# Moving work between VectorE, ScalarE and GpSimd in a fused token tower with a gated 16-expert layer

## The chip, the cores and the metric

The kernel runs on one core of one Trainium2 chip. The metric is the device time of one launch in microseconds (us). The unchanged kernel takes 697.65 us, the median of 3 runs (697.27 to 698.06).

## What is computed

The input is 16 spectrograms of 128x512 values, all of it float32. Each goes through a small tower of 1024 tokens of 64 channels:

```python
h = patches @ W.T + b + pos                       # 8x8 patches -> 64 channels
n = layernorm(h)                                  # first normalisation
k, v = ln_per_head(n), ln_per_head(n)             # 8 heads of 8 channels, two weights and biases
h = h + (n @ blockdiag(k.T @ v / N) + n)          # linear attention, no softmax
x = layernorm(h)                                  # second normalisation
top2 of (x @ gate_w + gate_b); w = softmax(top2)  # gate weights of 16 experts
moe = sum over the two experts of w * (relu(x @ w1[e] + b1[e]) @ w2[e] + b2[e])
h = h + layernorm(x + moe) * gamma + beta         # third normalisation
```

## The kernel before

Five engines run programs of their own, written out by hand and tied together by semaphores; each engine works strictly in the order of its program. The outer loop (`pipeline`, L256) has one step s per batch of 1024 tokens, and the batches overlap: in step s the experts of batch s run while batch s+3 is embedded, batch s+2 goes through attention and the second normalisation, batch s+1 gets its gate weights and batches s-1 and s-2 are finished.

**The expert layer.** All 16 experts are computed for all tokens and weighed by a gate that is zero for 14 of them. The hidden layer has 16 chunks of 128 rows (8 units of each expert) for two tiles of 512 tokens, so 32 slots in a step; slot q is chunk q // 2 of tile q % 2. The step has 4 rounds, and a round has a burst of 8 slots. `hidden` (L896) on TensorE writes a slot into one of 5 PSUM buffers (`ps`). A slot is then gated in one of two ways:

- on VectorE by one instruction, max(ps, -b1) * gate (L717); relu(x + b) is max(x, -b) + b, and the missing b goes through the output weights as a bias (`out_bias`, L738)
- on ScalarE and GpSimd by two: ScalarE does relu(ps + b1) into `rl` (L479), GpSimd multiplies it by the gate (L350)

Before the change even slots are VectorE's and odd slots GpSimd's (`on_pool`, L62), four each in a burst. `combine` (L909) multiplies the gated slots `hg` by the second weights one round later. `hidden` waits until the slot five before it has been read out of its PSUM buffer (L899 to L902): slot 5 of a burst waits for slot 0 of the same burst.

**The order within a round.** TensorE: the burst's 8 `hidden`, one or two small jobs of other batches, the 4 `combine` of the round before, more small jobs. VectorE (L763): a few instructions that empty PSUM, the burst's gates, then the small jobs. ScalarE (L486) and GpSimd (L357): the burst first, then small jobs. The small jobs that the change touches are these.

- Round 2, batch s+2: `attention` on TensorE (L860), `scale_attention` on ScalarE (L413, eight activations from PSUM that multiply by the first normalisation's 1/std), `add_attention` on GpSimd (L317, gives `h2`).
- Round 2, batch s+1, all on VectorE: `gate_sum`, `first_weight`, `second_weight`, `weigh_marks`, `sum_gates` (L684 to L706). They end in `gates`, which ScalarE spreads (`spread_gates`, L434) and TensorE turns in round 3 (`turn_gates`, L883).
- Round 3, batch s+2: `statistics` and `aggregate` on VectorE (L616 to L629), `root_again` on ScalarE (L422), `scale_again` and `normalise_again` on VectorE (L631 to L643, eight instructions (h2 - mean) * rstd), then for batch s+3 `token_squares` (L567), which needs `center_tokens` of GpSimd (L310) and `square_tokens` of ScalarE (L389).
- Batch s-2: `times_gamma` on GpSimd in round 2 and `add_residual` in round 3 (L333, L339); SyncE stores the result (L282).

Of the kernel before, what the change touches and what calls it, by code (L numbers as in the profile page):

```python
# [31 lines left out]
ALU = mybir.AluOpType  # L32
# [28 lines left out]

def on_pool(g):  # L62
    return g % TILES == 1


def pool_gated(g):

    return (g + 1) // TILES


def dve_gated(g):
    return g // TILES + 1
# [6 lines left out]
def tower(nc, patches, tok_w, pos, vectors, kv_weight, kv_bias, per_row, w1, w2, b2, fixed, out):  # L79
    with ExitStack() as ctx:  # L80
# [3 lines left out]
        def sem(name):  # L84
# [27 lines left out]
        wbs = sb("wbs", [P, C])  # L112
        b2f = sb("b2f", [P, C])
        b2m = sb("b2m", [P, 1])
        b2c = sb("b2c", [P, C])
        b2x = sb("b2x", [P, C])
        epsc = sb("epsc", [P, 1])
# [30 lines left out]
        std2 = sb("std2", [P, T])  # L148
        rstd2 = sb("rstd2", [P, T])
        xn = [sb(f"xn{i}", [P, T * C]) for i in range(3)]  # L150
# [45 lines left out]
        loaded, stored = sem("loaded"), sem("stored")  # L196
# [13 lines left out]
        std2_ready, rstd2_ready, xn_ready, hb_ready = (  # L210
            sem(x) for x in ("std2_ready", "rstd2_ready", "xn_ready", "hb_ready"))
# [44 lines left out]
        def pipeline(eng, step):  # L256
            for s in range(-3, B + 2):
                step(s, s % 2)
# [4 lines left out]
        def _(sp):  # L263
# [23 lines left out]
            def step(s, par):  # L287
# [4 lines left out]
                if has(s - 2):  # L292
                    store(s - 2)
# [5 lines left out]
        def _(pool):  # L299
# [4 lines left out]
            nc.gpsimd.memset(epsc[:, :], EPS).then_inc(ones_ready, 1)  # L304
            pool.wait_ge(zero_ready, 3)
# [16 lines left out]
            def exp_gap(k):  # L322
                pool.wait_ge(gap_ready, k + 1)
                wait(pool, wt2_ready, k)
                nc.gpsimd.tensor_tensor(egap[:, :], euler[:, :], gap[:, :], ALU.pow).then_inc(egap_ready, 1)  # L325

# [26 lines left out]
            def gate_burst(s, par, r):  # L353
                for q in range(r * BURST + 1, (r + 1) * BURST, TILES):
                    gate_chunk(s, par, q)

            def step(s, par):  # L357
                for r in range(ROUNDS):
                    if has(s):
                        gate_burst(s, par, r)  # L360
                    if r == 0 and has(s + 1):
# [15 lines left out]
        def _(act):  # L377
# [35 lines left out]
            def scale_attention(k, par):  # L413
                act.wait_ge(attended, k + 1)
                act.wait_ge(rstd1_ready, k + 1)
                wait(act, h2_ready, k)
                for t in range(T):
                    last = nc.scalar.activation(osc[:, block_of(t)], pa[:, block_of(t)], ACT.Copy,  # L418
# [612 lines left out]
```

## Time and profile before

| | us |
|---|---|
| median of 3 runs | 697.65 |
| the profiled execution, own time | 698.41 |
| its span, first to last instruction | 696.2 |
| busy in it: TensorE matmul / weight load | 642.0 / 304.0 |
| busy in it: VectorE / ScalarE / GpSimd | 508.6 / 362.3 / 451.4 |

Times in the profile are us from the start of the span unless they are marked ns. PE is TensorE, PEld its weight loads, DVE VectorE, ACT ScalarE, POOL GpSimd, SP SyncE. A float32 matmul appears as two records, so a burst's 8 `hidden` are 16 records of L906. The end of a matmul is modelled, and records of matmuls in flight overlap, so that a busy TensorE need not be a full one: the start of the next thing on it tells more. L12 is line 12 of the kernel before.

### The profile page before, as it was taken

Reading aid. Unit: us, or ns where it says so; the run is one execution under the profiler, and the core shown is the slowest. Engines: PE = TensorE matmul, PEld = TensorE weight load, DVE = VectorE, ACT = ScalarE, POOL = GpSimd, SP = SyncE. Lnnn points to the kernel's source line nnn. Section 1 sums busy time; section 2 is a strip of 40 time slices with the busy share of each in tenths; the row PEclk is TensorE's granted clock in tenths of the full one; section 3 lists DMA queues with packets and bytes.
Section 4 is the critical chain, followed back from the end, with each engine's and each line's share of the span. In section 5 each row is a group of like instructions: output and inputs, shape, how many; then the busy total and the mean of one; then the engine's idle time right before and its main releaser. Section 6 shows DMA issues by size and latency. Waiting matters only on the chain.

```text
span 696.2 us, 10865 instructions
## 1 busy us (share of the span) xinstructions
PE 642.0 (92%) x3136; PEld 304.0 (44%) x3136; DVE 508.6 (73%) x1499; ACT 362.3 (52%) x978; POOL 451.4 (65%) x364
## 2 busy tenths in 40 slices
PE   2468999999999999999999999999999999999991
PEld 1354445354444435444443535444453544444340
DVE  3776776969787896968788695978779696767330
ACT  1223453555564655556365655546475555645535
POOL 2224676658666775776678576766767586777672
PEclk9757999999999999999999999999999999999997
DMA  4000000000001010000001000000000000000000
GB/s 168 16 16 0 16 1 0 1 2 0 31 2 32 0 32 1 20 12 1 31 1 32 1 31 1 2 30 1 32 1 31 1 2 16 0 16 1 16 9 38
DMA packets 5868, 11.22 MB, mean 16 GB/s; under 512 B 1041, under 2 KB 1330, under 8 KB 5682
## 3 DMA queue, kind: packets, MB, share of 16 engines
q1 hardware_dynamic: 5426, 10.24, 4.3%
q8 instruction: 26, 0.43, 0.3%
q14 instruction: 32, 0.26, 0.1%
q10 hardware_dynamic: 288, 0.25, 0.1%
q0 software_dynamic: 96, 0.04, 0.0%
HBM read 6.33 MB, written 4.19 MB: 15 GB/s over the span
## 4 chain that ended last, share of the span: by engine, by line
PE 61%; DVE 25%; issue 10%; POOL 2%; ACT 1%; DMA 1%; POOLq 0%; DVEq 0%; ACTq 0%
PE ps L906 26%; PE py L917 20%; DVE xn L641 5%; DVE hg L717 5%; PE pa L846 3%; PE pm L830 2%; PE pm L879 2%; DVE gates L706 2%; PE py L924 2%; DVE halves L620 2%; DVE wt L694 1%; PE pm L873 1%; PE pm L839 1%; DVE hsum L541 1%; DVE stats L628 1%
## 5 line engine op out<-in xcount | busy, mean ns | idle before, releaser
L350 POOL TENSOR_TENSOR hg<-rl,gt 128x512 f32<-128x512 f32 x256 | 319.7, 1281 | 186.6 <-ACT rl L479 186.5
L906 PE MATMUL ps<-xs,w1f 64*128 64x512 f32 x1024 | 277.6, 616 | 6.0 <-DVE hg L717 6.0
L479 ACT ACTIVATE rl<-ps,b1s 128x512 f32<-128x512 f32 x256 | 174.6, 688 | 160.2 <-PE ps L906 160.1
L917 PE MATMUL py<-hg,w2s 128*64 128x512 f32 x1024 | 236.3, 598 | 0.0
L717 DVE SCALAR_TENSOR_TENSOR hg<-ps,nb,gt 128x512 f32<-128x512 f32 x256 | 185.5, 748 | 47.0 <-PE ps L906 35.1
L906 PEld LDWEIGHTS ps<-xs,w1f 64*128 64x128 f32 x1024 | 119.3, 188 | 141.9 <-issue 99.1
L917 PEld LDWEIGHTS py<-hg,w2s 128*64 128x64 f32 x1024 | 67.9, 136 | 121.1 <-issue 115.1
L641 DVE TENSOR_SCALAR xn<-h,stats,rstd 128x64 f32<-128x64 f32 x128 | 57.0, 517 | 0.6
L418 ACT ACTIVATE osc<-pa,rstd 128x64 f32<-128x64 f32 x128 | 28.1, 330 | 21.3 <-PE pa L864 21.3
L602 DVE COPY maug<-pa 65x65 f32<-65x65 f32 x16 | 3.6, 223 | 47.1 <-PE pa L846 47.1
L320 POOL TENSOR_TENSOR h<-osc,h 128x512 f32<-128x512 f32 x16 | 20.4, 1272 | 25.9 <-ACT osc L418 25.9
L469 ACT ACTIVATE yn<-yc,rstd 128x64 f32<-128x64 f32 x128 | 32.5, 337 | 4.9 <-DVE rstd L757 4.9
L450 ACT ACTIVATE yt<-py 128x512 f32<-128x512 f32 x16 | 9.6, 598 | 46.9 <-PE py L917 46.9
L325 POOL TENSOR_TENSOR egap<-fixed_sb,gap 128x8 f32<-128x8 f32 x16 | 26.5, 1657 | 10.3 <-DVE gap L662 10.3
L455 ACT ACTIVATE sq<-yc 128x64 f32<-128x64 f32 x128 | 30.9, 249 | 0.9 <-DVE yc L753 0.9
L437 ACT ACTIVATE spread<-gates 128x1024 f32<-128x1024 f32 x16 | 17.0, 1061 | 26.0 <-DVE gates L706 26.0
L846 PE MATMUL pa<-naug 128*65 128x65 f32 x256 | 20.8, 242 | 8.6 <-DVE naug L594 8.6
L336 POOL TENSOR_TENSOR yg<-yn,vectors_sb 128x512 f32<-128x512 f32 x16 | 21.1, 1317 | 11.0 <-ACT yn L469 11.0
L830 PE MATMUL pm<-wt,xin 128*128 128x128 f32 x128 | 20.6, 311 | 6.7 <-DMA wt<-in_tok_w 6.7
L330 POOL TENSOR_TENSOR hb<-h,vectors_sb 128x512 f32<-128x512 f32 x16 | 26.1, 1633 | 0.0
L455 ACT ACTIVATION_READ_ACCUMULATOR sq<-yc 128x1 f32 x128 | 24.9, 195 | 0.0
L392 ACT ACTIVATE sqt<-hcen 128x512 f32<-128x512 f32 x16 | 10.1, 630 | 26.7 <-POOL hcen L314 26.7
(93 smaller groups left out, 664.2 us busy)
## 6 DMA issues: line engine op xcount, KB each, us to landing
xin<-in_patches SPq DMA_DIRECT2D x16, 256.0 KB, 2.6
out<-res SPq DMA_DIRECT2D x16, 256.0 KB, 2.0
w1f<-in_w SPq DMA_DIRECT2D x1, 1024.0 KB, 5.4
w2f<-in_w SPq DMA_DIRECT2D x1, 512.0 KB, 6.2
posb<-in_pos SPq DMA_DIRECT2D x1, 256.0 KB, 3.8
fixed_sb<-in_fixed ACTq DMA_DIRECT2D x1, 140.0 KB
vectors_sb<-in_vectors ACTq DMA_DIRECT2D x1, 104.0 KB, 4.4
wt<-in_tok_w POOLq DMA_DIRECT2D x2, 16.0 KB, 4.6
```

Source lines behind the costliest of these rows:

```text
L325: nc.gpsimd.tensor_tensor(egap[:, :], euler[:, :], gap[:, :], ALU.pow).then_inc(egap_ready, 1)
L350: nc.gpsimd.tensor_tensor(hg[g % GRING][:, :], rl[n % RRING][:, :], gt[par][:, tile_of(q)], ALU.mult).then_inc(gated_pool, 1)
L418: last = nc.scalar.activation(osc[:, block_of(t)], pa[:, block_of(t)], ACT.Copy, scale=rstd1[par][:, t:t + 1])
L455: last = nc.scalar.activation(sq3[:, block_of(t)], yc[:, block_of(t)], ACT.Square, accum_out=ss3[:, t:t + 1])
L469: last = nc.scalar.activation(yn[:, block_of(t)], yc[:, block_of(t)], ACT.Copy, scale=rstd3[:, t:t + 1])
L479: nc.scalar.activation(rl[n % RRING][:, :], ps[g % SRING][:, :], ACT.Relu, bias=b1s[:, c:c + 1]).then_inc(relu_done, 1)
L641: last = nc.vector.tensor_scalar(xn[k % 3][:, block_of(t)], h2[:, block_of(t)], stats2[:, t, 0:1], rstd2[:, t:t + 1], ALU.subtract, ALU.mult)
L717: nc.vector.scalar_tensor_tensor(hg[g % GRING][:, :], ps[g % SRING][:, :], nb1[:, c:c + 1], gt[par][:, tile_of(q)], ALU.max, ALU.mult).the ...
L830: last = nc.tensor.matmul(pm[:, j * P:(j + 1) * P], xin[par][:, j * P:(j + 1) * P], wt[:, :], start=True, stop=True)
L846: last = nc.tensor.matmul(pa[0:C + 1, 0:C + 1], naug[:, t, :], naug[:, t, :], start=(t == 0), stop=(t == T - 1))
L906: nc.tensor.matmul(ps[g % SRING][:, :], w1f[rows, c * P:(c + 1) * P], xs[par][rows, :], start=True, stop=True).then_inc(s_done, 1)
L917: last = nc.tensor.matmul(py[tile * C:(tile + 1) * C, :], w2s[:, c * C:(c + 1) * C], hg[(g + tile) % GRING][:, :], start=c == 0, stop=c == ...
```

## The change

- `POOL_SLOTS = (1, 3, 5)`: of a burst's eight slots ScalarE and GpSimd take three, VectorE five (0, 2, 4, 6, 7). The counters that other engines wait for follow. Since slot 7 belongs to tile 1, that tile gets a bias of its own (`b2y`), built once from a second sum in `out_bias`.
- The attention scaling moves from ScalarE (eight activations) to VectorE (one multiply).
- The gate weights move from VectorE to GpSimd: gate sum, second weight, the two weighed marks and their sum. The one reciprocal stays on VectorE.
- The second normalisation moves from VectorE to ScalarE as scale * h2 + shift, with shift = -mean * rstd made by GpSimd (`shift_again`) from a negated mean that ScalarE makes. Statistics move to the end of VectorE's round 2, `root_again` ahead of ScalarE's burst in round 3, `scale_again` into VectorE's burst of round 3, and the normalisation itself behind ScalarE's burst of round 3.
- `times_gamma` moves one round later, `add_residual` into round 0 of the next step, and the store one step later; the loop gets one more step.

```diff
+POOL_SLOTS = (1, 3, 5)
 def on_pool(g):
-    return g % TILES == 1
+    return g % BURST in POOL_SLOTS
...
# SyncE
-                if has(s - 2):
-                    store(s - 2)
+                if has(s - 3):
+                    store(s - 3)
...
# GpSimd
+            def gate_sum(k):
+                pool.wait_ge(egap_ready, k + 1)
+                wait(pool, wt1_ready, k)
+                nc.gpsimd.tensor_tensor(gden[:, :], egap[:, :], one8[:, :], ALU.add).then_inc(gden_ready, 1)
+            def weigh_experts(k):
+                pool.wait_ge(wt1_ready, k + 1)
+                pool.wait_ge(hits_ready, k + 1)
+                wait(pool, spread_ready, k)
+                nc.gpsimd.tensor_tensor(wt2[:, :], egap[:, :], wt1[:, :], ALU.mult).then_inc(wt2_ready, 1)
+                nc.gpsimd.tensor_tensor(experts(gat1), experts(hit1), per_block(wt1, NE),
+                                        ALU.mult).then_inc(gats_ready, 1)
+                pool.wait_ge(wt2_ready, k + 1)
+                nc.gpsimd.tensor_tensor(experts(gat2), experts(hit2), per_block(wt2, NE),
+                                        ALU.mult).then_inc(gats_ready, 1)
+                pool.wait_ge(gats_ready, 2 * k + 2)
+                nc.gpsimd.tensor_tensor(gates[:, :], gat1[:, :], gat2[:, :], ALU.add).then_inc(gates_ready, 1)
+            def shift_again(k):
+                pool.wait_ge(rstd2_ready, k + 1)
+                pool.wait_ge(nmean2_ready, k + 1)
+                wait(pool, xn_ready, k)
+                nc.gpsimd.tensor_tensor(shift2[:, :], nmean2[:, :], rstd2[:, :],
+                                        ALU.mult).then_inc(shift2_ready, 1)
...
+                for n in POOL_SLOTS:
+                    gate_chunk(s, par, r * BURST + n)
+                    if r == 3 and n == POOL_SLOTS[0] and has(s + 2):
+                        shift_again(s + 2)
...
+                    if r == 0 and has(s - 3):
+                        add_residual(s - 3)
                     if r == 0 and has(s + 1):
                         add_beta(s + 1)
                     if r == 1 and has(s + 1):
                         exp_gap(s + 1)
+                        gate_sum(s + 1)
                     if r == 2 and has(s + 2):
                         add_attention(s + 2, par)
-                    if r == 2 and has(s - 2):
-                        times_gamma(s - 2)
+                    if r == 2 and has(s + 1):
+                        weigh_experts(s + 1)
                     if r == 3 and has(s + 3):
                         center_tokens(s + 3, 1 - par)
                     if r == 3 and has(s - 2):
-                        add_residual(s - 2)
+                        times_gamma(s - 2)
...
# ScalarE
+                nc.scalar.activation(nmean2[:, :], stats2[:, :, 0], ACT.Copy,
+                                     scale=-1.0).then_inc(nmean2_ready, 1)
+            def normalise_again(k):
+                act.wait_ge(shift2_ready, k + 1)
...
+                for t in range(T):
+                    last = nc.scalar.activation(xn[k % 3][:, block_of(t)], h2[:, block_of(t)], ACT.Identity,
+                                                bias=shift2[:, t:t + 1], scale=rstd2[:, t:t + 1])
...
+                    if r == 3 and has(s + 2):
+                        root_again(s + 2)
                     if has(s):
                         relu_burst(s, r)
...
-                    if r == 2 and has(s + 2):
-                        scale_attention(s + 2, par)
+                    if r == 2 and has(s + 3):
+                        square_heads(s + 3)
                     if r == 2 and has(s + 1):
                         spread_gates(s + 1)
...
+                    if r == 3 and has(s + 2):
+                        normalise_again(s + 2)
                     if r == 3 and has(s + 1):
                         copy_gates(s + 1, 1 - par, 0)
                         copy_gates(s + 1, 1 - par, 1)
...
# VectorE
+            def scale_attention(k, par):
+                dve.wait_ge(attended, k + 1)
+                wait(dve, h2_ready, k)
+                nc.vector.tensor_tensor(blocks(osc), blocks(pa), per_block(rstd1[par]),
+                                        ALU.mult).then_inc(osc_ready, 1)
...
+                nc.vector.tensor_reduce(wbt[:, :], wb[:, :].rearrange("p (r m c) -> p c r m", r=ROUNDS, c=C)
+                                        [:, :, :, BURST // TILES - 1], AX_X, ALU.add).then_inc(bias_summed, 1)
...
+                for n in range(BURST):
+                    if n not in POOL_SLOTS:
+                        gate_chunk(s, par, r * BURST + n)
+                    if r == 3 and n == 2 and has(s + 2):
+                        scale_again(s + 2)
...
+                    if r == 2 and has(s + 2):
+                        scale_attention(s + 2, par)
                     if r == 2 and has(s + 1):
-                        gate_sum(s + 1)
                         first_weight(s + 1)
-                        second_weight(s + 1)
-                        weigh_marks(s + 1)
-                        sum_gates(s + 1)
...
-                    if r == 3 and has(s + 2):
+                    if r == 2 and has(s + 2):
                         statistics(s + 2, 0)
                         statistics(s + 2, 1)
                         aggregate(s + 2)
                     if r == 3 and has(s + 3):
                         head_squares(s + 3)
-                    if r == 3 and has(s + 2):
-                        scale_again(s + 2)
-                        normalise_again(s + 2)
-                    if r == 3 and has(s + 3):
                         token_squares(s + 3)
...
# TensorE
-                pe.wait_ge(gated_dve, dve_gated(g))
+                pe.wait_ge(gated_dve, dve_gated(g + 1))
                 pe.wait_ge(gated_pool, pool_gated(g + 1))
...
-                    for tile in range(TILES):
-                        last = nc.tensor.matmul(py[tile * C:(tile + 1) * C, :], (b2x, b2c)[tile][:, :],
+                    for tile in range(TILES):
+                        last = nc.tensor.matmul(py[tile * C:(tile + 1) * C, :], (b2x, b2y)[tile][:, :],
```

## Rows read from the trace of the kernel before

**Rows 1.** The page, busy time of TensorE and VectorE, share of the span, instructions.

```profile
PE 642.0 (92%) x3136; PEld 304.0 (44%) x3136; DVE 508.6 (73%) x1499; ACT 362.3 (52%) x978; POOL 451.4 (65%) x364
```

**Rows 2.** The chain that ended last, one period: start, duration, what.

```profile
344.52 3.88 PE ps L906 x16
...
358.52 0.75 DVE hg L717
...
375.60 0.75 DVE hg L717
...
376.40 1.98 PE ps L906 x6
```

**Rows 3.** The timeline of TensorE, same period: start, duration, engine, line, operation.

```profile
359.15 1.06 PE L864 MATMUL pa<-am,ht 128*128 128x128 f32 x8
...
363.72 2.84 PE L906 MATMUL ps<-xs,w1f 64*128 64x512 f32 x10
...
368.62 0.66 PE L892 MATMUL pm<-fixed_sb,spread 128*128 128x128 f32 x4
...
373.23 2.84 PE L906 MATMUL ps<-xs,w1f 64*128 64x512 f32 x10
...
378.31 0.66 PE L873 MATMUL pm<-fixed_sb,xn 128*128 128x128 f32 x4
```

**Rows 4.** The timeline of TensorE, the same burst of the first and last like period.

```profile
173.13 2.84 PE L906 MATMUL ps<-xs,w1f 64*128 64x512 f32 x10
...
573.38 2.84 PE L906 MATMUL ps<-xs,w1f 64*128 64x512 f32 x10
```

**Rows 5.** The timeline of VectorE, same period.

```profile
345.61 3.33 DVE L717 SCALAR_TENSOR_TENSOR hg<-ps,nb,gt 128x512 f32<-128x512 f32 x4 [0.64 <-PE ps L906]
...
359.62 0.90 DVE L694 TENSOR_TENSOR wt<-egap,wt 128x8 f32<-128x8 f32 x1
...
362.11 1.37 DVE L706 TENSOR_TENSOR gates<-gat 128x128 f32<-128x128 f32 x1
363.41 0.67 DVE L541 TENSOR_REDUCE hsum<-h 128x64 f32<-128x512 f32 x1
...
365.92 2.75 DVE L717 SCALAR_TENSOR_TENSOR hg<-ps,nb,gt 128x512 f32<-128x512 f32 x4
368.58 1.10 DVE L620 BATCH_NORM_STATS2 halves<-h 128x6 f32<-128x64 f32 x8
...
370.84 0.20 DVE L634 RECIPROCAL rstd<-std 128x8 f32<-128x8 f32 x1
371.08 4.01 DVE L641 TENSOR_SCALAR xn<-h,stats,rstd 128x64 f32<-128x64 f32 x8
```

**Rows 6.** The timeline of GpSimd, same period.

```profile
356.75 4.98 POOL L350 TENSOR_TENSOR hg<-rl,gt 128x512 f32<-128x512 f32 x4 [3.75 <-ACT rl L479]
362.07 1.27 POOL L320 TENSOR_TENSOR h<-osc,h 128x512 f32<-128x512 f32 x1 [0.34 <-ACT osc L418]
```

**Rows 7.** Groups of instructions with shapes kept apart: line, engine, operation, tiles, xcount | busy us, mean ns.

```profile
L479 ACT ACTIVATE rl<-ps,b1s 128x512 f32<-128x512 f32 x256 | 174.6, 688 | 160.2 <-PE ps L906 160.1
...
L469 ACT ACTIVATE yn<-yc,rstd 128x64 f32<-128x64 f32 x128 | 32.5, 337 | 4.9 <-DVE rstd L757 4.9
...
L325 POOL TENSOR_TENSOR egap<-fixed_sb,gap 128x8 f32<-128x8 f32 x16 | 26.5, 1657 | 10.3 <-DVE gap L662 10.3
...
L437 ACT ACTIVATE spread<-gates 128x1024 f32<-128x1024 f32 x16 | 17.0, 1061 | 26.0 <-DVE gates L706 26.0
...
L753 DVE TENSOR_TENSOR yc<-pm,xn 128x512 f32<-128x512 f32 x16 | 10.9, 684 | 2.3 <-ACT yn L469 2.2
...
L444 ACT ACTIVATE gt<-pm 128x512 f32<-128x512 f32 x16 | 9.5, 593 | 0.7 <-PE pm L892 0.7
...
L300 POOL MEMSET wt<- 128x128 f32 x1 | 0.2, 205 | 0.3 <-POOLq L1020 0.3
```

**Rows 8.** The timeline of VectorE in the start of the pipeline.

```profile
47.74 0.29 DVE L706 TENSOR_TENSOR gates<-gat 128x128 f32<-128x128 f32 x1
```

More of the change, by code:

```diff
@@ L57 @@
 EPS = 1e-5
+POOL_SLOTS = (1, 3, 5)
 def on_pool(g):
-    return g % TILES == 1
+    return g % BURST in POOL_SLOTS
 def pool_gated(g):
-    return (g + 1) // TILES
+    return g // BURST * len(POOL_SLOTS) + sum(x <= g % BURST for x in POOL_SLOTS)
 def dve_gated(g):
-    return g // TILES + 1
+    return g + 1 - pool_gated(g)
 def has(batch):
@@ L256, in pipeline @@
         def pipeline(eng, step):
-            for s in range(-3, B + 2):
+            for s in range(-3, B + 3):
                 step(s, s % 2)
@@ L360, in step @@
                         gate_burst(s, par, r)
+                    elif r == 3 and has(s + 2):
+                        shift_again(s + 2)
+                    if r == 0 and has(s - 3):
+                        add_residual(s - 3)
                     if r == 0 and has(s + 1):
@@ L411, in copy_t @@
                 nc.scalar.activation(tm[:, :], pa[0:C + 1, 128:128 + C], ACT.Copy).then_inc(t_copied, 1)
[L413 to L418, printed above, removed]
-                                                scale=rstd1[par][:, t:t + 1])
-                last.then_inc(osc_ready, 1)
             def root_again(k):
@@ L482, in relu_burst @@
             def relu_burst(s, r):
-                for q in range(r * BURST + 1, (r + 1) * BURST, TILES):
-                    relu(s, q)
+                for n in POOL_SLOTS:
+                    relu(s, r * BURST + n)
             def step(s, par):
                 for r in range(ROUNDS):
+                    if r == 3 and has(s + 2):
+                        root_again(s + 2)
                     if has(s):
@@ L624, in aggregate @@
                 dve.wait_ge(halves_ready, 2 * k + 2)
-                wait(dve, xn_ready, k)
+                wait(dve, nmean2_ready, k)
                 wait(dve, std2_ready, k)
@@ L634, in scale_again @@
                 nc.vector.reciprocal(rstd2[:, :], std2[:, :]).then_inc(rstd2_ready, 1)
-            def normalise_again(k):
-                dve.wait_ge(rstd2_ready, k + 1)
-                wait(dve, yc_ready, k - 2)
-                wait(dve, x_turned, k - 2)
-                for t in range(T):
-                    last = nc.vector.tensor_scalar(xn[k % 3][:, block_of(t)], h2[:, block_of(t)],
-                                                   stats2[:, t, 0:1], rstd2[:, t:t + 1], ALU.subtract, ALU.mult)
-                last.then_inc(xn_ready, 1)
             def experts(buf):
@@ L676, in mark_experts @@
                 dve.wait_ge(topf_ready, k + 1)
+                wait(dve, gates_ready, k)
                 for hit, n in ((hit1, 0), (hit2, 1)):
@@ L759, in gate_burst @@
             def gate_burst(s, par, r):
-                for q in range(r * BURST, (r + 1) * BURST, TILES):
-                    gate_chunk(s, par, q)
+                for n in range(BURST):
[3 more added lines that the diff above has]
+                        scale_again(s + 2)
             def step(s, par):
@@ L777, in step @@
                         gate_burst(s, par, r)
+                    elif r == 3 and has(s + 2):
+                        scale_again(s + 2)
                     if r == 0 and has(s + 2):
@@ L813, in step @@
                         head_squares(s + 3)
-                    if r == 3 and has(s + 2):
-                        scale_again(s + 2)
-                        normalise_again(s + 2)
-                    if r == 3 and has(s + 3):
                         token_squares(s + 3)
```

46 lines of the change are left out of this document (20 added, 26 removed).

## The prediction

> **What bounds the kernel now.** I read the busy shares first, then the chain that ended last, then the timelines of one period. The page has TensorE busy for 92% of the span and VectorE for 73% [rows 1], which looks like a kernel bound by matmuls. The chain says otherwise for part of every period: it runs on TensorE up to 358.52, then through VectorE's gating at 358.52 until that of 375.60, and returns to TensorE at 376.40 [rows 2]. So for some 17.9 of 40 us VectorE sets the pace. The period is (573.38 - 173.13) / 10 = 40.03 us, and between these two starts lie eleven such periods [rows 4].
>
> What that costs is read from the bursts of `hidden`. In round 1 a burst lasts 3.88 us [rows 2]; in round 3 it takes 363.72 to 368.62, 4.90 us; in round 0 of the next step 373.23 to 378.31, 5.08 us [rows 3]. So 1.02 and 1.20 us of each period are stalls that a free VectorE would not cause: slot 5 waits for VectorE to have gated slot 0. The reasons stand in VectorE's timeline: in round 3 the first gate starts at 365.92, behind round 2's jobs; in round 0 it starts at 375.60, behind the normalisation at 371.08 [rows 2, 5]. In round 1 the first gate starts 345.61 - 344.52 = 1.1 us after the burst [rows 2, 5]; unhindered it would start near 364.8 and 374.3. More than 1.02 + 1.20 us a period can't be won here, since the stall left in a burst of 3.88 us has the same waits after the change (slots 0 and 2 stay VectorE's, slot 1 ScalarE's).
>
> **The change part by part.**
>
> *Round 0's stall.* Behind round 3's gates VectorE loses `normalise_again`, 4.01 us [rows 5], and the reciprocal moves into the burst. It gains the gate of slot 7, 2.75 / 4 = 0.69 us [rows 5]. It still ends with `token_squares`, which waits for ScalarE, so what is late next is that chain. My schedule, on the clock of this period: ScalarE's relu of slot 1 ends at 366.9 (below); GpSimd gates it in 4.98 / 4 = 1.25 us [rows 6] and makes the shift, to 368.4; then slots 3 and 5, to 370.9, and the centring of tokens, at most the add's 1.27 [rows 6], say 1.1, to 372.0. ScalarE normalises from 368.4: eight activations like L469, 32.5 / 16 = 2.03 us, each with one per-partition operand more, for which I take the difference of L479 and L444, 688 - 593 = 95 ns [rows 7]. That is 2.8 us, to 371.2; two gate copies of 0.59 [rows 7] to 372.3, the square of as many columns, some 0.6, to 372.9. VectorE's sum over 512 columns, 0.67 as L541 [rows 5], ends at 373.6. Round 0's burst will start at about 372.9 and ask for the gate at 374.0. The chain fits with 0.4 us to spare, so I take the whole 1.20: 11 x 1.20 = 13.2 us off.
>
> *Round 3's stall.* From the last even gate of round 2 at 358.52 to the first of round 3 VectorE now needs 365.92 - 358.52 = 7.40 us. Removed are four of the five gate-weight jobs, which fill 359.3 to 363.4 but for a reciprocal of 0.2 [rows 5]. Added are slot 7's gate (0.69), the scaling, and the statistics, 370.84 - 368.58 = 2.26 less the head squares, a sum like L541 of some 0.6, that stay behind, so 1.7 [rows 5]. The scaling reads PSUM and one SBUF operand over 128x512, as `add_ffn` does in 684 ns [rows 7]; it can't start before attention ends at 359.15 + 1.06 = 360.2 [rows 3]. So: gates to 359.95, scaling 360.25 to 360.9, reciprocal to 361.1, the sums and centring that now start at 363.41 and end 0.6 (`add_ffn`) before the gate of 365.92, 1.9 us [rows 5], to 363.0, statistics to 364.7, `add_ffn` 0.6, first gate at 365.3. GpSimd's attention add of 1.27 us [rows 6] runs from 361.0 to 362.3, in time for the statistics.
>
> That is 0.6 better than 365.92, but some jobs wait for GpSimd. The sum of the gates took 0.29 us while the pipeline filled and GpSimd was idle [rows 8], and 1.37 beside GpSimd's add of 362.07 to 363.34, ending just behind it [rows 5, 6]; the tiny second weight took 0.90 beside the gating [rows 5, 6]. Centring the heads and its two small scalings stay on VectorE and now meet four more GpSimd instructions. The bounds are no wait, 0.6 us gained, and a wait for each new instruction, up to 0.9 us, hence 0.3 lost. I take the middle, 0.3 gained: 11 x 0.3 = 3.3 off, between 6.6 off and 3.3 on.
>
> By the Trainium skill ("SBUF — State Buffer", SBUF: two separate sides) VectorE and GpSimd hold a port pair for a whole instruction when VectorE reads two SBUF tensors, and the loser blocks. The trace agrees: 0.29 against 1.37 us. By this rule the upper wait would be the one to take, and this term about nothing.
>
> *ScalarE's relu in round 3.* It now stands behind `root_again`, which waits for VectorE's statistics and, on ScalarE, for the spreading of the gates, which waits for GpSimd. GpSimd's four instructions follow the add at 362.3. What one costs the trace doesn't show: below, a fill of 128 columns takes 0.205 us; above, the power over 8 columns takes 1.66 [rows 7]. Nearest in kind is the gating multiply, 1.25 us for 512 columns [rows 6]: a quarter is 0.31, and a fixed part on top makes some 0.45 for each of three, 0.2 for the 8-column one, 1.55 in all. With waits behind VectorE, up to 0.7, the gates are ready by 364.5, spread (1.06, [rows 7]) by 365.6, root and negated mean by 366.2, relu of slot 1 (0.69) by 366.9. TensorE needs it one slot pair, some 0.86 us, after slot 0's gate has ended at 366.4, so at 367.2. It costs nothing as long as this chain has its 0.3 us.
>
> The Trainium skill ("GPSIMD Engine Reference", 4.1 Engine selection and 3.1) speaks against this move: elementwise work with two inputs is about half as fast on GpSimd, 2.6 cycles an element. By it 128 columns take 0.28 us and a dispatch, an estimate that leaves the sum as it is.
>
> *Edits at nothing.* Fewer relus and GpSimd gates: 1.25 us a round off an engine that isn't late. GpSimd's gate sum lies behind the power in round 1, its shift behind slot 1. Slot 7 lengthens rounds 0 and 1 by 0.69 on VectorE; both end in waits for TensorE. Gamma, residual and store move into gaps of GpSimd; SyncE has the same loads and stores, now a load ahead of a store. In the last steps nothing else runs, so multiply, residual and store follow each other as before.
>
> *The start.* Here everything is serial. Two more VectorE instructions in `out_bias`, some 0.7 us; the gate weights now follow the attention add on GpSimd, up to 2 us later; ScalarE normalises before it copies the first gates; against it the scaling is about 1 us shorter. I take 1.5 us on, between 0 and 4.
>
> **Sum:** 13.2 + 3.3 - 1.5 = 15.0 us off. The profiled execution took 698.41 (span 696.2, 2.2 around it), so 683.4; it was 0.76 above the median, hence 682.7. I say **682.5**.
>
> **The rivals.**
>
> *Both stalls go.* VectorE's waits behind GpSimd cost nothing, and its round 2 is earlier than I laid out. 11 x 2.22 = 24.4 off and no loss at the start: 673. For: VectorE's busy time falls. Against: attention ends only at 360.2 and nearly 4 us of VectorE's jobs follow it.
>
> *Round 0 still waits, for another chain.* Relu, GpSimd's gate and shift, eight activations, two copies, square and sum have 0.4 us to spare. 1 us more in any of them puts half a stall back: 13.2 falls to 6.6, 689; all of it, 696.
>
> *Slower, by GpSimd's price.* If a GpSimd instruction of 128 columns costs what the 512 cost, 1.25, all four take 5.0 instead of 1.55. After 0.3 of slack, relu, burst and period end 3.1 later; with 1.5 gained otherwise that is 1.6 lost, 11 x 1.6 = 18, and 5 at the start: 721. It decides from 1.55 + 0.3 + 1.5 = 3.35 us for the four, 0.84 each. Against it: the fill of 128 columns at 0.205. For it: the power at 1.66.
>
> *The change buys nothing.* If the 92% were true and the stalls only moved into matmuls that overlap anyway, 697.6. Against: rounds 1 and 2 show the same burst in 3.88.
>
> **How the numbers follow.** My forecast 0.58, both stalls gone 0.14, round 0 waits 0.13, GpSimd's price 0.10, nothing 0.05. What a measurement tells from no change is about 0.2%, 1.4 us. Faster: 0.58 + 0.14 + 0.12 = 0.84; same: 0.05 and a hundredth of round 0's case, 0.06; slower 0.10. The range goes from the fast rival, 672, to past the half-returned stall, 692; the forecast's own bounds (677 to 688) lie inside.
>
> **What would show it.** Right: round 0's burst at 3.9 us, round 3's at 4.4 to 5.0, a period of 38.4 to 38.8; GpSimd's 128-column instructions near 0.45; the eight normalisations at 2.8 us. Wrong: round 0's burst still at 5, with the first gate behind `token_squares`; round 3's burst above 5, with slot 6 waiting for ScalarE behind `root_again`; a VectorE that waits over 1 us behind GpSimd in round 2; or the loss at the start above 4 us.

## The result, and the profile after

| | median, us | lowest to highest | ratio to before, 95% interval |
|---|---|---|---|
| before | 697.86 | 697.27 to 700.40 (4 runs) | |
| after | 676.89 | 675.29 to 678.60 (4 runs) | 0.9693 (0.9653 to 0.9734) |

The change is 3.1% faster; 676.9 lies inside the forecast's range and 5.6 us under its figure. The profiled execution of after took 675.29 (span 673.1) against 698.41 (span 696.2), 23.1 us less. Runs of one kernel differ by up to 4.5 us (e6: 670.87 to 675.39), so below the small steps are read from bursts in a trace and the ratios only confirm them.

The page of after: busy time by engine, and the shares of the chain that ended last by engine.

```profile
PE 621.1 (92%) x3136; PEld 306.5 (46%) x3136; DVE 447.0 (66%) x1373; ACT 333.1 (49%) x930; POOL 403.5 (60%) x397
...
PE 87%; issue 3%; POOL 1%; DVE 0%; POOLq 0%; ACT 0%
```

Against [rows 1] TensorE still shows 92%, as misleading as before, but VectorE has left the chain: in [rows 2] it carried whole stretches of a period, now it has 0%. (A stall inside a burst is still counted as TensorE's there, since the chain shows a burst as one piece.) A like period on TensorE, in the timeline (start, duration, engine, line, operation):

```profile
322.71 3.94 PE L936 MATMUL ps<-xs,w1f 64*128 64x512 f32 x16
326.59 0.66 PE L903 MATMUL pm<-fixed_sb,xn 128*128 128x128 f32 x4
...
352.02 4.32 PE L936 MATMUL ps<-xs,w1f 64*128 64x512 f32 x16
356.27 0.66 PE L922 MATMUL pm<-fixed_sb,spread 128*128 128x128 f32 x4
...
360.88 3.70 PE L936 MATMUL ps<-xs,w1f 64*128 64x512 f32 x15
```

A burst is again measured from its first row to the next kind of row. Round 0's burst takes 326.59 - 322.71 = 3.88 us where [rows 3] have 5.08; round 3's takes 356.27 - 352.02 = 4.25 where they have 4.90. The period is 360.88 - 322.71 = 38.17 instead of 40.03. VectorE's timeline behind attention and into round 0:

```profile
348.54 0.69 DVE L667 TENSOR_TENSOR osc<-pa,rstd 128x512 f32<-128x512 f32 x1 [0.32 <-PE pa L894]
...
350.69 0.68 DVE L606 TENSOR_TENSOR hc<-h,hmean 128x512 f32<-128x512 f32 x1
...
352.99 0.66 DVE L784 TENSOR_TENSOR yc<-pm,xn 128x512 f32<-128x512 f32 x1
353.56 1.40 DVE L744 SCALAR_TENSOR_TENSOR hg<-ps,nb,gt 128x512 f32<-128x512 f32 x2
...
360.39 0.69 DVE L618 TENSOR_REDUCE ss<-sqt 128x8 f32<-128x512 f32 x1 [2.63 <-ACT sqt L437]
362.04 2.47 DVE L744 SCALAR_TENSOR_TENSOR hg<-ps,nb,gt 128x512 f32<-128x512 f32 x3 [0.96 <-PE ps L936]
```

In round 3 the first gate starts at 353.56, 1.54 us after the burst and straight behind `add_ffn` (L784): VectorE still sets that stall. In round 0 it waits 0.96 us for TensorE, so VectorE is early there; in [rows 5] it came straight out of the normalisation. GpSimd beside it:

```profile
349.31 1.28 POOL L330 TENSOR_TENSOR h<-osc,h 128x512 f32<-128x512 f32 x1 [0.53 <-DVE osc L667]
...
350.71 0.93 POOL L350 TENSOR_TENSOR gat<-hit,wt 128x128 f32<-128x128 f32 x1
351.60 0.40 POOL L353 TENSOR_TENSOR gat<-hit,wt 128x128 f32<-128x128 f32 x1
352.07 0.46 POOL L356 TENSOR_TENSOR gates<-gat 128x128 f32<-128x128 f32 x1
```

**Where the 23.1 us come from**, burst by burst of the two traces. Eleven like bursts of each kind: round 0 gives 11 x 1.20 = 13.2, round 3 gives 11 x 0.66 = 7.2. The bursts of the first three steps, which the forecast left out, give another 3.4; 1.4 of that is the second burst (5.32 before, 3.88 after), which the last section shows to go with the clock and not with the change. The start costs 1.0 in these two traces (the second burst begins at 66.34 instead of 65.36). Together 22.8; of the other 0.3, some 0.2 are two slightly long bursts in the last steps of before.

### The profile page after: what moved, and what is told of

It reads as the page before. It is cut to its first block, busy times and chain, and to the rows that moved or that the text cites. A ratio compares the mean times of both kernels' runs of the same rounds, so it can differ in the third digit from the quotient of the medians.

```text
span 673.1 us, 10705 instructions
## 1 busy us (share of the span) xinstructions
PE 621.1 (92%) x3136; PEld 306.5 (46%) x3136; DVE 447.0 (66%) x1373; ACT 333.1 (49%) x930; POOL 403.5 (60%) x397
## 4 chain that ended last, share of the span: by engine, by line
PE 87%; issue 3%; POOL 1%; DVE 0%; POOLq 0%; ACT 0%
PE ps L936 37%; PE py L947 33%; PE pm L909 2%; PE pa L876 2%; PE py L954 2%; PE pa L894 2%; PE pm L860 2%; PE pm L922 1%; PE pm L963 1%; PE pm L869 1%; PE pm L903 1%; PE pa L922 1%; PE pa L887 1%; POOL yg L374 1%; POOL hg L388 0%
## 5 line engine op out<-in xcount | busy, mean ns | idle before, releaser
L388 POOL TENSOR_TENSOR hg<-rl,gt 128x512 f32<-128x512 f32 x192 | 240.1, 1276 | 199.1 <-ACT rl L527 199.1
L744 DVE SCALAR_TENSOR_TENSOR hg<-ps,nb,gt 128x512 f32<-128x512 f32 x320 | 232.4, 746 | 68.5 <-PE ps L936 51.2
L936 PE MATMUL ps<-xs,w1f 64*128 64x512 f32 x1024 | 259.6, 613 | 0.0
L527 ACT ACTIVATE rl<-ps,b1s 128x512 f32<-128x512 f32 x192 | 130.4, 686 | 136.8 <-PE ps L936 136.6
L936 PEld LDWEIGHTS ps<-xs,w1f 64*128 64x128 f32 x1024 | 124.6, 187 | 112.6 <-issue 101.6
L432 ACT ACTIVATE sq<-hc 128x512 f32<-128x512 f32 x16 | 10.1, 632 | 81.7 <-DVE hc L606 81.7
L472 ACT ACTIVATE xn<-h,shift,rstd 128x64 f32<-128x64 f32 x128 | 44.3, 434 | 1.1 <-POOL shift L362 1.1
L618 DVE TENSOR_REDUCE ss<-sqt 128x8 f32<-128x512 f32 x16 | 11.0, 686 | 41.5 <-ACT sqt L437 41.5
L368 POOL TENSOR_TENSOR hb<-h,vectors_sb 128x512 f32<-128x512 f32 x16 | 23.2, 1449 | 1.7
```

Source lines behind the costliest of these rows:

```text
L388: nc.gpsimd.tensor_tensor(hg[g % GRING][:, :], rl[n % RRING][:, :], gt[par][:, tile_of(q)], ALU.mult).then_inc(gated_pool, 1)
L472: last = nc.scalar.activation(xn[k % 3][:, block_of(t)], h2[:, block_of(t)], ACT.Identity, bias=shift2[:, t:t + 1], scale=rstd2[:, t:t + 1])
L527: nc.scalar.activation(rl[n % RRING][:, :], ps[g % SRING][:, :], ACT.Relu, bias=b1s[:, c:c + 1]).then_inc(relu_done, 1)
L744: nc.vector.scalar_tensor_tensor(hg[g % GRING][:, :], ps[g % SRING][:, :], nb1[:, c:c + 1], gt[par][:, tile_of(q)], ALU.max, ALU.mult).the ...
L936: nc.tensor.matmul(ps[g % SRING][:, :], w1f[rows, c * P:(c + 1) * P], xs[par][rows, :], start=True, stop=True).then_inc(s_done, 1)
```

## Experiments

All bursts and periods in one table (round 0 and round 3 in the steady state, before's round 3 as the mean of 4.90 to 4.92; rounds 1 and 2 took 3.88 in every kernel but the last two, where they hold a small job as round 0 does). "Late" is the time from the start of round 3's burst to VectorE's first gate in it.

| kernel | round 0 | late | round 3 | period | median, us | ratio, 95% interval |
|---|---|---|---|---|---|---|
| before | 5.08 | 2.20 | 4.91 | 40.03 | 696.3 to 698.4 | |
| after | 3.88 | 1.54 | 4.25 | 38.17 | 676.89 | 0.9693 (0.9653 to 0.9734) |
| e1: four slots | 3.88 | 2.47 | 5.18 | 39.09 | 689.99 | 0.9904 (0.9866 to 0.9942) |
| e2: weights on VectorE | 3.88 | 3.38 | 6.08 | 40.00 | 705.65 | 1.0137 (1.0102 to 1.0172) |
| e3: normalisation on VectorE | 3.94 | 1.54 | 4.25 | 38.22 | 677.57 | 0.9728 (0.9692 to 0.9763) |
| e4: scaling on ScalarE | 3.88 | 1.93 | 4.64 | 38.56 | 683.40 | 0.9809 (0.9778 to 0.9840) |
| e5: before, slots alone | 4.29 | 2.00 | 4.70 | 39.03 | 682.49 | 0.9792 (0.9771 to 0.9812) |
| e6: `add_ffn` in the burst | 3.88 | 1.16 | 3.88 | 37.79 | 673.31 | 0.9662 (0.9637 to 0.9688) |
| e7: relu first | 3.88 | 1.54 | 4.25 | 38.17 | 677.00 | 0.9717 (0.9696 to 0.9738) |
| e8: both | 3.88 | 1.16 | 3.88 | 37.80 | 673.15 | 0.9657 (0.9632 to 0.9682) |
| e9: before, short GpSimd gates | 3.88 | 1.16 | 3.88 | 37.79 | 675.28 | 0.9661 (0.9636 to 0.9686) |
| e10: small jobs behind slot 4 | 5.27 with its job | | 3.88 | 40.4 | 711.80 | 1.0190 (1.0169 to 1.0211) |
| e11: small jobs behind slot 3 | 4.42 with its job | | 3.88 | 37.96 | 675.70 | 0.9694 (0.9667 to 0.9720) |

Ratios are to runs of before on the same chip. One relation fits the column of round 3: burst = 3.88 + (late - 1.16), to 0.02 us in every row; round 0 of before obeys it too (373.23 to 375.60 is 2.37 late: 5.09 by it, 5.08 measured).

**The four parts of the change, one undone at a time.** Four slots each again, the rest as in after:

```diff
-POOL_SLOTS = (1, 3, 5)
+POOL_SLOTS = (1, 3, 5, 7)
-        (b2x, b2y)[tile][:, :],
+        (b2x, b2c)[tile][:, :],
```

> The changed kernel with the slots as before: four a burst for VectorE, four for ScalarE and GpSimd, everything else changed. Theory: the fifth VectorE slot pays for itself, since GpSimd and ScalarE have one job less in front of their small jobs. In round 3 GpSimd's centring comes 1.25 us later, so the square and token_squares do, which had about 0.9 us to spare before round 0's first gate; in round 2 the attention add comes 0.7 later, and with it the gates, root_again and the relu of slot 1. Round 3's burst 4.25 to 4.7, round 0's 3.88 to 4.2, together 0.4 to 1.0 us a period: 680 to 688 in all. Rival: VectorE was the only engine that mattered, and 0.69 us less on it a round makes round 3's burst shorter: 672 to 676.

The other three parts alone are worth 6.3 us (696.26 to 689.99). VectorE gates less than in after and yet comes 0.9 later. Its timeline and GpSimd's in round 2:

```profile
359.72 1.22 DVE L595 TENSOR_SCALAR hmean<-hsum 128x64 f32<-128x64 f32 x1
...
360.99 0.97 DVE L606 TENSOR_TENSOR hc<-h,hmean 128x512 f32<-128x512 f32 x1
...
364.15 1.40 DVE L744 SCALAR_TENSOR_TENSOR hg<-ps,nb,gt 128x512 f32<-128x512 f32 x2
```

```profile
354.70 4.96 POOL L388 TENSOR_TENSOR hg<-rl,gt 128x512 f32<-128x512 f32 x4 [3.48 <-ACT rl L527]
359.61 1.28 POOL L330 TENSOR_TENSOR h<-osc,h 128x512 f32<-128x512 f32 x1
```

GpSimd's fourth gate pushes the attention add to 359.61, and VectorE's `hmean` (starts 359.72, 1.22 us; in after 0.58, in e2, beside an idle GpSimd, 0.18) ends with that add at 360.9. `hc` beside the first `gat` takes 0.97 instead of 0.68. From the scaling on, these two make the whole difference to after: 0.64 + 0.29 = 0.93.

The gate weights back on VectorE, at the place they have in before:

```diff
-                    if r == 2 and has(s + 1):
-                        weigh_experts(s + 1)
+                        gate_sum(s + 1)
                         first_weight(s + 1)
+                        second_weight(s + 1)
+                        weigh_marks(s + 1)
+                        sum_gates(s + 1)
```

> The changed kernel with the gate weights (gate sum, second weight, weighed marks, their sum) back on VectorE in round 2. Theory: VectorE's way from round 2's last gate to round 3's first is what sets round 3's burst, and the weights lengthen it by 1.1 us of their own and up to 1.3 us of waiting behind GpSimd's attention add, about 2 us in all: round 3's burst 6.2 us instead of 4.25, a period 2 us longer, 695 to 701. Rival: what the change bought came from round 0 and the normalisation; the weights fit into VectorE's idle time: 677 to 681.

This is slower than before: round 3 goes to 6.08. On VectorE's timeline the weights take 367.58 to 369.88, 2.3 us, of which 1.02 is the tiny second weight that ends with GpSimd's add (367.75 to 369.02):

```profile
368.02 1.02 DVE L737 TENSOR_TENSOR wt<-egap,wt 128x8 f32<-128x8 f32 x1
...
369.88 0.68 DVE L586 TENSOR_REDUCE hsum<-h 128x64 f32<-128x512 f32 x1
```

So once scaling and statistics stand in VectorE's round 2, the weights have no room there. The normalisation back on VectorE (statistics stay in round 2):

```diff
+                for t in range(T):
+                    last = nc.vector.tensor_scalar(xn[k % 3][:, block_of(t)], h2[:, block_of(t)],
+                                                   stats2[:, t, 0:1], rstd2[:, t:t + 1], ALU.subtract, ALU.mult)
```

> The changed kernel with the normalisation itself back on VectorE, behind the head squares of round 3 (no shift on GpSimd, no negated mean). Statistics, root and reciprocal stay where the change put them. Theory: round 0's stall went because statistics, reciprocal and normalisation together (some 6 us) left the end of VectorE's round 3; with the normalisation back, 4 us beside GpSimd's work, round 0's first gate comes about 0.4 us late: round 0's burst 4.2 to 4.4 instead of 3.88, 678 to 683. Rival: the normalisation alone was the stall, and all 1.20 us of it come back: 688 to 692.

It costs 0.05 us a period. VectorE's timeline in round 3 and at the start of round 0:

```profile
359.83 3.91 DVE L686 TENSOR_SCALAR xn<-h,stats,rstd 128x64 f32<-128x64 f32 x8
...
364.25 3.92 DVE L744 SCALAR_TENSOR_TENSOR hg<-ps,nb,gt 128x512 f32<-128x512 f32 x5
```

The eight instructions are there at nearly their old length, 3.91 us, and the gate at 364.25 is only 1.23 after the burst at 363.02. With statistics done in round 2, VectorE has room for them. The attention scaling back on ScalarE, eight activations as in before:

```diff
-                nc.vector.tensor_tensor(blocks(osc), blocks(pa), per_block(rstd1[par]),
-                                        ALU.mult).then_inc(osc_ready, 1)
+                for t in range(T):
+                    last = nc.scalar.activation(osc[:, block_of(t)], pa[:, block_of(t)], ACT.Copy,
+                                                scale=rstd1[par][:, t:t + 1])
```

> The changed kernel with the attention scaling back on ScalarE (eight activations of 1.75 us in all instead of one VectorE instruction of 0.69). Theory: the chain scaling, GpSimd's add, gate weights, spread, root_again, relu of slot 1 has no slack left (the relu starts about 0.6 us late as it is), so 1.06 us more go into round 3's burst: 5.0 to 5.4 instead of 4.25, 684 to 692. Rival: round 3's first gate on VectorE sets the burst and the relu has slack; VectorE is 0.69 us shorter, but its statistics wait for the add 0.4 us longer: 4.3 to 4.7, 677 to 682.

Round 3 goes to 4.64, in the rival's range, and the time to 683.4, just above it; the theory that the relu behind `root_again` would be late as well (a burst of 5.0 and more) fell. ScalarE's and then VectorE's row:

```profile
352.26 1.75 ACT L463 ACTIVATE osc<-pa,rstd 128x64 f32<-128x64 f32 x8 [1.65 <-PE pa L903]
```

```profile
355.39 1.11 DVE L685 BATCH_NORM_STATS2 halves<-h 128x6 f32<-128x64 f32 x8 [1.71 <-POOL h L330]
```

The scaling takes 1.75 us there instead of 0.69, the add starts later, and VectorE stands idle 1.71 before the statistics.

**The slots alone**, put into the kernel before:

```diff
+POOL_SLOTS = (1, 3, 5)
-    return g % TILES == 1
+    return g % BURST in POOL_SLOTS
-                for q in range(r * BURST, (r + 1) * BURST, TILES):
-                    gate_chunk(s, par, q)
+                for n in range(BURST):
+                    if n not in POOL_SLOTS:
+                        gate_chunk(s, par, r * BURST + n)
```

> The kernel before with one part of the change alone: slots 0, 2, 4, 6, 7 on VectorE, 1, 3, 5 on ScalarE and GpSimd (with tile 1's own bias). Theory: in the kernel before, VectorE's way to the first gate of rounds 3 and 0 sets the stalls, and slot 7 lengthens each of the two by 0.69 us, less what its waits behind GpSimd shrink because GpSimd's burst is 1.25 us shorter: period 40.03 to between 40.4 and 41.4, 702 to 714. Rival: the five slots are worth as much alone as they were inside the change, where four cost 0.93 us a period: 685 to 690.

The theory (a loss, since VectorE gets four more gates a period and loses nothing) fell, and the rival was still too cautious. The slots alone give 14.8 us (697.33 to 682.49), over twice what the other three parts give together, and 14.8 + 6.3 = 21.1 is the whole change (21.0 measured). The two steady bursts hold 11 x (0.79 + 0.21) = 11.0 of the 14.8; the rest lies in the start and the first steps. VectorE's timeline:

```profile
353.06 0.29 DVE L711 TENSOR_TENSOR gates<-gat 128x128 f32<-128x128 f32 x1
...
354.80 1.28 DVE L558 TENSOR_SCALAR nmean<-sum 128x8 f32<-128x8 f32 x1
...
363.17 2.41 DVE L646 TENSOR_SCALAR xn<-h,stats,rstd 128x64 f32<-128x64 f32 x8
```

and GpSimd's:

```profile
348.23 3.73 POOL L355 TENSOR_TENSOR hg<-rl,gt 128x512 f32<-128x512 f32 x3 [4.61 <-ACT rl L484]
353.55 1.27 POOL L325 TENSOR_TENSOR h<-osc,h 128x512 f32<-128x512 f32 x1 [1.59 <-ACT osc L423]
354.79 1.27 POOL L341 TENSOR_TENSOR yg<-yn,vectors_sb 128x512 f32<-128x512 f32 x1
```

GpSimd's burst ends at 351.96 and its next instruction starts at 353.55. In that gap VectorE's weights run at 0.29 us, where in [rows 5] the sum of the gates took 1.37. The eight normalisations take 2.41 instead of 4.01. The one that still meets GpSimd shows the price: `nmean`, 8 columns wide, starts with GpSimd's multiply at 354.8 and ends with it, 1.28 us later.

**The lock measured by itself.** Before, with GpSimd's gates cut to 8 of 512 columns, so that they take 0.20 us instead of 1.25; VectorE's program is untouched but for one wait at the start, while GpSimd clears the gated buffers:

```diff
-                nc.gpsimd.tensor_tensor(hg[g % GRING][:, :], rl[n % RRING][:, :], gt[par][:, tile_of(q)],
+                nc.gpsimd.tensor_tensor(hg[g % GRING][:, 0:T], rl[n % RRING][:, 0:T],
+                                        gt[par][:, q % TILES * W:q % TILES * W + T],
```

> The kernel before, four slots each, with GpSimd gating only the first 8 of a slot's 512 columns (the gate of the other columns of odd slots is left out, they stay zero). No instruction of VectorE's or ScalarE's is taken away. Theory, as it stands after the slots alone: VectorE was late because its small instructions that read two SBUF operands, or scale from SBUF to SBUF, waited behind GpSimd's gating of 1.25 us a slot; without these the gate weights take some 1.4 us instead of 4.1 and the normalisation about 2 instead of 4.0, and both stalls go nearly: round 3's burst at most 4.3, round 0's at most 4.0, VectorE's busy time in a period down from 31.8 to 26 to 28 us, 668 to 678. Rival: VectorE's own work is too long in rounds 2 and 3, and GpSimd's share in it is small: bursts 4.9 and 5.0 stay, 692 to 698.

All four bursts are 3.88, the period is 37.79 and the time 675.3: both stalls of before are gone without one instruction taken off VectorE. GpSimd's results come earlier too in e9, but VectorE wasn't waiting for them: in before, from behind its gates of round 2 to its first gate of round 0, it is busy for 16.10 of 16.41 us (windows view, its columns are explained below).

```profile
359.19:375.60 16.41, 16.26 (x76) 6.60 (x74) 16.10 (x44) 9.15 (x21) 12.70 (x12) 1.00 0.07 19
```

Its groups (shapes kept apart; busy us, mean ns), first of before, then of this kernel:

```profile
L641 DVE TENSOR_SCALAR xn<-h,stats,rstd 128x64 f32<-128x64 f32 x128 | 57.0, 517 | 0.6
...
L699 DVE TENSOR_TENSOR gat<-hit,wt 128x128 f32<-128x128 f32 x16 | 19.1, 1193 | 1.7
L706 DVE TENSOR_TENSOR gates<-gat 128x128 f32<-128x128 f32 x16 | 19.0, 1185 | 0.6
```

```profile
L645 DVE TENSOR_SCALAR xn<-h,stats,rstd 128x64 f32<-128x64 f32 x128 | 30.3, 309 | 0.6
...
L703 DVE TENSOR_TENSOR gat<-hit,wt 128x128 f32<-128x128 f32 x16 | 5.6, 350 | 1.7
L710 DVE TENSOR_TENSOR gates<-gat 128x128 f32<-128x128 f32 x16 | 4.7, 292 | 0.6
```

The same instructions on the same operands, 517 against 309 ns, 1193 against 350, 1185 against 292. The difference, which the trace calls busy, was waiting. One period of each kernel by the windows view (stretch; busy us and count of PE, PEld, DVE, ACT, POOL; granted clock, DMA share, GB/s), in the order before, e5, e9, after, e1:

```profile
333.20:373.23 40.03, 39.55 (x198) 18.22 (x197) 31.80 (x94) 22.55 (x62) 28.11 (x23) 1.00 0.04 14
```

```profile
325.48:364.51 39.03, 39.03 (x199) 18.41 (x197) 31.79 (x98) 19.82 (x57) 22.58 (x18) 1.00 0.05 15
```

```profile
326.06:363.85 37.79, 37.79 (x198) 18.61 (x197) 27.45 (x94) 22.36 (x61) 11.05 (x22) 1.00 0.05 15
```

```profile
322.71:360.88 38.17, 38.17 (x199) 18.66 (x197) 27.46 (x86) 20.66 (x58) 25.12 (x24) 1.00 0.05 15
```

```profile
332.37:371.46 39.09, 38.66 (x198) 18.42 (x196) 26.42 (x81) 23.20 (x63) 30.00 (x29) 1.00 0.05 15
```

Before and e9 have the same 94 instructions on VectorE: 31.80 against 27.45, so at least 4.35 us of a period were waits. In e5 VectorE has four instructions more, 4 x 0.69 = 2.76 us, and is no busier: about as much waiting went with GpSimd's four gates. And e1 has the least busy VectorE of all and a longer period than after: busy time doesn't tell which instruction comes late. The Trainium skill ("SBUF — State Buffer", SBUF: two separate sides) says that VectorE and GpSimd share one port pair as an exclusive lock, held for a whole instruction, and that the loser blocks. These runs agree, 1185 against 292 ns, and in both directions: in after GpSimd's first `gat` takes 0.93 against 0.40 of the second, while VectorE's `hc` (350.69, 0.68) runs beside it at the length it has beside an idle GpSimd in e2 (0.69).

**What is left in after's round 3**: 4.25 against 3.88. `add_ffn` moved behind VectorE's second gate of that burst:

```diff
                 for n in range(BURST):
                     if n not in POOL_SLOTS:
                         gate_chunk(s, par, r * BURST + n)
+                    if r == 3 and n == 2 and has(s - 1):
+                        add_ffn(s - 1)
...
-                    if r == 3 and has(s - 1):
+                    if r == 3 and has(s - 1) and not has(s):
```

> The changed kernel with VectorE's add_ffn in round 3 moved from ahead of the burst's gates to behind the gate of slot 2. Theory: what is left of round 3's stall is VectorE's first gate, 0.38 us late because add_ffn (0.57) stands before it, and the relu of slot 1 (0.6 late) has slack, as the scaling on ScalarE showed: round 3's burst 3.88 to 3.95, period 37.8, 4 us less than the changed kernel, 670 to 674. Rival: the late relu behind root_again binds next: round 3's burst 4.1 to 4.25, 675 to 677.

The first gate comes 1.16 after the burst, the stall is gone, and the period is 37.79. VectorE's timeline (the burst starts at 351.43):

```profile
352.59 1.61 DVE L744 SCALAR_TENSOR_TENSOR hg<-ps,nb,gt 128x512 f32<-128x512 f32 x2
354.12 0.68 DVE L784 TENSOR_TENSOR yc<-pm,xn 128x512 f32<-128x512 f32 x1
```

Then ScalarE's relu of slot 1 ahead of `root_again`, alone and with the former:

```diff
+                    if r == 3 and n == POOL_SLOTS[0] and has(s + 2):
+                        root_again(s + 2)
```

> The changed kernel with ScalarE's relu of slot 1 ahead of root_again in round 3. Theory: the relu doesn't set the burst, VectorE's first gate does: round 3's burst stays 4.25, same time as the changed kernel within 0.2%. Rival: the relu behind root_again is part of the stall: round 3's burst 3.9 to 4.1, 672 to 675.

> Both moves: add_ffn behind slot 2's gate on VectorE and the relu of slot 1 ahead of root_again on ScalarE. Theory: no more than add_ffn's move alone brings, 670 to 674, round 3's burst 3.88. Rival: only both together free the burst, 670 to 673, where add_ffn's move alone gave 675 to 677.

The relu's order changes nothing, alone (4.25, 677.0) or on top (3.88, 673.2 against 673.3). The chain over `root_again` has slack in after and in e6. e6 and e8 are the fastest versions: 3.4% under before, and 0.5% under e7, which has after's bursts and ran on the same chip (673.3 / 677.0).

**Is there more in a burst of 3.88?** Four slot pairs at 0.86 make 3.44 of it; the 0.44 left could be an idle wait. TensorE's small job of rounds 0 to 2 put into the burst, behind slot 4 (e10, shown) or with `r * BURST + 3` behind slot 3 (e11), on top of e6:

```diff
+                    if q == r * BURST + SRING - 1:
+                        small_jobs(s, r)
```

> The changed kernel with add_ffn behind slot 2's gate, and TensorE's first small job of rounds 0, 1 and 2 (turning x, turning the tokens and times_v, turning the results) put between slots 4 and 5 of the burst instead of behind it. Theory: a burst of 3.88 us is 3.43 us of matmuls (8 slots, two at a time, 0.86 us a pair) and 0.45 us in which slot 5 waits for VectorE's gate of slot 0; a small job of 0.59 us fills that wait. Three bursts a period gain 0.45 each, less some 0.2 given back in round 3: period 36.4 to 36.9 instead of 37.8, 655 to 664. Rival: the 0.45 us are not a wait but what TensorE needs for these matmuls: 670 to 675, as without the move.

> As the kernel before this one (add_ffn behind slot 2's gate, TensorE's first small job of rounds 0, 1 and 2 inside the burst), but the small job stands between slots 3 and 4 instead of 4 and 5. Theory, after the last run: an even and an odd slot run side by side, a pair in 0.86 us, and a break behind slot 4 left slots 4 and 7 alone, five times 0.86 instead of four; the 0.45 us of a whole burst is slot 5 coming late for its pair. A break behind slot 3 keeps the pairs, and after two pairs and 0.59 us of small job slot 5's buffer is free: the three bursts and their job take 4.0 us instead of 4.47, less some 0.2 to 0.4 a period given back in round 3: period 36.4 to 36.9, 654 to 661. Rival: any break in a burst costs a start, so 673 or more.

TensorE's timeline of one such burst, first e10, then e11:

```profile
339.27 2.84 PE L938 MATMUL ps<-xs,w1f 64*128 64x512 f32 x10
342.04 0.66 PE L905 MATMUL pm<-fixed_sb,xn 128*128 128x128 f32 x4
342.63 1.98 PE L938 MATMUL ps<-xs,w1f 64*128 64x512 f32 x6
344.54 3.65 PE L949 MATMUL py<-hg,w2s 128*64 128x512 f32 x16
```

```profile
359.15 1.99 PE L938 MATMUL ps<-xs,w1f 64*128 64x512 f32 x8
...
361.65 1.99 PE L938 MATMUL ps<-xs,w1f 64*128 64x512 f32 x8
```

Behind slot 3 burst and job take 361.65 - 359.15 + 1.92 = 4.42 together against 3.88 + 0.59 = 4.47, and the period is no shorter (37.96 against e6's 37.79). Behind slot 4, after an odd number of slots, the two parts take 2.77 + 1.91 = 4.68 instead of 3.88 and the kernel is slower than before. So a job put into a burst wins nothing. That doesn't make all of 3.88 TensorE's own: each of e11's halves takes 1.92, two pairs at 0.86 and 0.20, and by the same reckoning a whole burst without a wait would take 4 x 0.86 + 0.20 = 3.64 (an estimate). Some 0.24 may be slot 5's wait, as e11's theory has it; what breaking the burst costs, its rival, is then about as much. These runs don't separate the two.

## Why the prediction was right, and where it wasn't

- **Direction: right; size: low, but inside the range.** Forecast 15.0 us off, measured 21.0 between medians. Three of the named signs of "right" came as named: round 0 at 3.88, 128-column instructions on GpSimd at 0.40 to 0.46 where they don't wait (forecast 0.45), the normalisations at 2.77 (2.8). Two came out better than named: round 3 at 4.25 (4.4 to 5.0) and the period at 38.17 (38.4 to 38.8). None of the signs of "wrong" came.
- **Round 0's stall**: 13.2 forecast, 13.2 measured, but the agreement proves little: 1.20 was all there was to win, so any sufficient relief gives this number. The step laid it to `normalise_again` leaving VectorE. With the other three parts and four slots (e1) the stall is indeed gone, but there the statistics have left round 3 as well. e3 puts the normalisation back and loses 0.06; e5 leaves both where they were and gets 0.79 of the 1.20 by the slots alone. So in the change as it stands the move isn't needed; the normalisation moved by itself was not run. Its 4.01 us were partly waits behind GpSimd: 2.41 in e5, 1.91 in the like period of e9, though 3.91 in e3, where it meets the last of GpSimd's gates and two of its small jobs.
- **Round 3's stall**: 3.3 forecast, 7.2 measured. The mechanism was right, the term mis-sized. Its bounds were 0.6 gained with no wait (first gate 1.58 after the burst) and 0.3 lost with a wait for each new instruction. The middle of these is 0.15, or 1.7 in all, and not the 0.3 that was taken; and the upper wait, said to make the term about nothing, would by the same bounds have made it 3.3 on. The measured 1.54 lies at the end without waits. Some remained: `hmean` took 0.58 beside GpSimd's add (0.18 in e2), but where `hc` met `gat`, GpSimd was the one that waited (0.93).
- **"Edits at nothing"** is the step that was wrong. It called the fewer GpSimd gates "1.25 us a round off an engine that isn't late", and counted slot 7 as pure cost to VectorE. GpSimd wasn't late, but its gates of 1.25 us held up VectorE's two-operand and normalising instructions. By e5 this edit is worth 14.8 of the 21.1 us, and e9 shows why. That the total still came out near is luck in part: the forecast gave the whole 15.0 to the other three parts, and alone (e1) they are worth 6.3.
- **ScalarE's relu in round 3**: forecast 0.3 us of slack; e7 and e8 show that the relu doesn't set the burst even where it is late. After's root starts at 353.52, 1.5 after the burst, and moving the relu ahead of it wins nothing.
- **The start**: 1.5 forecast, 1.0 measured between the two traces, but the start differs from trace to trace: e6, e7 and e8 have after's program up to there, and their second burst begins at 67.99 to 68.10, 2.6 to 2.7 after before's. **The sum** counted like periods alone (between the two starts of [rows 4] lie ten; eleven is the count of the bursts of each kind, and as such right); the stalls of the first steps gave 2.0 more, the clock of the second burst 1.4.
- **The rivals.** GpSimd's price (721) fell: the four instructions took 2.0 us with the wait in them, against a break-even of 3.35. Round 0 didn't wait for another chain: `token_squares` ends at 361.08, 0.96 before the gate is asked for. "Both stalls go" (673) was nearly it, and e6 makes it true by one moved instruction.

## What to carry to other kernels

When two engines can hold each other up, read an instruction's duration against the same instruction at a quiet moment of the same trace: 1.37 against 0.29 us in [rows 5, 8] said that VectorE's busy time was partly waiting. Then the cheapest way to relieve VectorE may be to shorten GpSimd's burst, even by giving VectorE part of it. And for a stall, ask when its first instruction starts and what stands straight ahead of it: moving one 0.6 us add behind two gates was worth the last 0.37 us of round 3's stall.

## What was not expected of the hardware

The granted TensorE clock of the start differs between executions, and the second burst goes with it. In the windows view, columns as above, that burst of before, after, e6 and e8:

```profile
65.36:70.68 5.32, 5.32 (x17) 2.37 (x16) 2.81 (x6) 2.07 (x3) 2.31 (x2) 0.72 0.00 2
```

```profile
66.34:70.22 3.88, 3.88 (x19) 1.93 (x17) 2.81 (x6) 2.07 (x3) 1.91 (x2) 1.00 0.01 2
```

```profile
67.99:71.87 3.88, 3.88 (x18) 1.93 (x16) 2.81 (x6) 2.06 (x3) 1.91 (x2) 1.00 0.01 2
```

```profile
68.10:73.36 5.26, 5.26 (x18) 2.38 (x17) 2.82 (x6) 2.06 (x3) 2.32 (x2) 0.73 0.00 2
```

Up to this burst e8 and e6 run the same program, yet it took 5.26 us at a mean clock of 0.73 in the one and 3.88 at 1.00 in the other. In both TensorE had idled for 0.68 us shortly before, so what set the clock stays open. In the other kernels with whole bursts it is the same: 3.88 where the clock was 1.00 (e4, e5, e7), 4.9 to 5.8 where it was 0.62 to 0.79 (e1, e2, e3, e9). In before the first 3 us of the burst ran at 0.50 to 0.52 (1.2 of 2.4 GHz) and the rest at 1.00. So the 1.4 us between before and after in this burst go with a clock that differs without the change too.

The first burst is another matter. It took 6.40 us in after and 6.38 in e6 and e7; VectorE's first gate in it came 3.69, 3.68 and 3.67 late, and by the relation above that gives 6.41, 6.40 and 6.39. There VectorE's gate set the length. The view reads 0.50 for after over 56 to 60 us and 1.00 for e6 over its first burst, but the first four starts of pairs of matmuls lie at 0, 1.01, 1.87 and 2.72 us in both, against 0, 0.53, 0.96 and 1.39 in a steady burst; so in that stretch of e6 the reading of 1.00 can't be taken as it stands.
